# A weight look-up by ScalarE's masks and VectorE's predicated copies, and reciprocal sums spread by DMA

### Which function is being tuned?

```python
def _L0_attn_ref(x, wq, wk, wv, wo):
    ...
    for each chunk of 128 keys:
        exp_new = exp(scores - new_max[..., None])
        new_sum = scale_prev * s + exp_new.sum(axis=-1)
        new_out = scale_prev[..., None] * o + einsum('bhqk,bhkd->bhqd', exp_new, vc)
    out = o / s[..., None]
    return out @ wo

def _L0_ffn_ref(x, lut, gate_idx, up_idx, down_idx):
    # each index matrix holds integers from 0 to 15, 688 x 256 or 256 x 688
    gate = x @ lut[gate_idx].T
    up = x @ lut[up_idx].T
    return (silu(gate) * up) @ lut[down_idx].T

x = x + _L0_attn_ref(xn, ...) + _L0_ffn_ref(xn, ...)
```

### What does the change do?

For a table value j, before, VectorE compares the indices with j and adds hit x lut[j] to the weights. Now ScalarE writes Relu(index + 1 - j), which is not zero where the index is at least j, and VectorE copies lut[j] over the weights where that mask is not zero, for j = 1 to 15 in rising order. ScalarE also converts the indices to bf16 and fills the weights with lut[0], which GpSimd filled with zeros before. The masks have three buffers, and ScalarE writes them two look-up steps ahead of VectorE.

For query tiles 4 to 7 of each group the entries T45/T56/T67/T78 are gone. Their reciprocals (128 x 4) go by DMA to DRAM and come back with a second DMA in all partitions; the product with them reads them in another order of axes.

```diff
-ENTRIES = BLOCKS + TT
+BY_DMA = 4
+ENTRIES = BLOCKS + BY_DMA
...
+MASKS = 3
+LOOK_UPS = 2 * (LUT - 1)
...
-M53 V41 T45 T44 O3 V42 V43 E52 E53 L L T50 M60 S60
+M53 V41 T44 O3 V42 V43 E52 E53 L L T50 M60 S60
...
-E62 E63 T56 O4 V53 M70 T55 S70
+E62 E63 O4 V53 M70 T55 S70
...
-V63 V64 V65 E72 L T67 L L T66 E73 P0 P1 T70 L V66 P2 R7 T71 T72 P3 P4 T73 V70 V71 T74 L
-V72 V73 T75 T76 O6 L L L L P5 T78 T77 V74 V75 L P6 V76 V77 L P7 P8 P9 O7 L
+V63 V64 V65 E72 L L L T66 E73 P0 P1 T70 L V66 P2 R7 T71 T72 P3 P4 T73 V70 V71 T74 L
+V72 V73 T75 T76 O6 L L L L P5 T77 V74 V75 L P6 V76 V77 L P7 P8 P9 O7 L
...
-        rbc = ra.tile("rbc", [P, BANK], F32)
+        rbc = ra.tile("rbc", [P, 2, BANK], F32)
...
-        hit = ra.tile("hit", [P, 2, PIECE // 2], BF16)
+        from_on = ra.tile("from_on", [P, MASKS, PIECE // 2], BF16)
...
+            def spread_sums(g):
+
+                for u in range(BY_DMA, TT):
+                    k, odd = spread_no(g, u), u % 2
+                    if k > 1:
+                        sp.wait_ge(r_in[odd], 16 * (k - 1))
+                    sp.wait_ge(rc, g * TT + u + 1)
+                    sp.dma_start(sums[odd], rsum[:, u % 2, :]).then_inc(r_out[odd], 16)
+                    sp.wait_ge(r_out[odd], 16 * k)
+                    sp.wait_ge(onorm, g * TT + u - 1)
+                    sp.dma_start(rbc[:, odd, :], sums[odd:odd + 1].rearrange("a q h -> a (q h)").broadcast_to([P, P * HG])
+                                 ).then_inc(r_in[odd], 16)
...
-            pool.memset(w0[:], 0.0).then_inc(s_pool, 1)
+            pool.iota(below_i[:], [[-1, LUT]], base=1, channel_multiplier=0).then_inc(s_below, 1)
+            pool.wait_ge(s_below, 1)
+            pool.tensor_copy(below[:], below_i[:]).then_inc(s_below, 1)
...
+            def index_masks(g, n):
+
+                if n == 0:
+                    act.wait_ge(s_idx, (g + 1) * 16)
+                    if g > 0:
+                        act.wait_ge(s_mask, g * LOOK_UPS)
+                    act.activation(idxb[:], idx_st[:], ACT.Copy).then_inc(s_idxb, 1)
+                    act.wait_ge(s_idxb, g + 1)
+                    act.wait_ge(s_lut, 16)
+                    act.wait_ge(s_below, 2)
+                    act.activation(w0[:, g * PIECE:(g + 1) * PIECE], idxb[:], ACT.Identity, scale=0.0,
+                                   bias=lut_sb[:, 0:1]).then_inc(s_first, 1)
+                m = n + 2
+                if m == 2 * LUT or m == 2 * LUT + 1:
+                    return
+                if m >= 2 + MASKS:
+                    act.wait_ge(s_piece, g * LOOK_UPS + m - 1 - MASKS)
+                elif g > 0:
+                    act.wait_ge(s_piece, g * LOOK_UPS)
+                cols = slice(m % 2 * (PIECE // 2), (m % 2 + 1) * (PIECE // 2))
+                act.activation(from_on[:, m % MASKS, :], idxb[:, cols], ACT.Relu,
+                               bias=below[:, m // 2:m // 2 + 1]).then_inc(s_mask, 1)
...
-                if n == 0:
-                    dve.wait_ge(s_idx, (g + 1) * 16)
-                    dve.tensor_copy(idxb[:], idx_st[:]).then_inc(s_idxb, 1)
-                    dve.wait_ge(s_idxb, g + 1)
-                    compare(0)
-                dve.wait_ge(s_piece, g * (4 * LUT) + 2 * n + 1)
-                dve.scalar_tensor_tensor(out=piece, in0=hit[:, half, :], scalar=lut_sb[:, j:j + 1], in1=piece,
-                                         op0=ALU.mult, op1=ALU.add).then_inc(s_piece, 1)
-                if n + 1 < 2 * LUT:
-                    compare(n + 1)
+                if j == 0:
+                    return
+                dve.wait_ge(s_mask, g * LOOK_UPS + n - 1)
+                if j == 1:
+                    dve.wait_ge(s_first, g + 1)
+                else:
+                    dve.wait_ge(s_piece, g * LOOK_UPS + n - 3)
+                dve.copy_predicated(piece, from_on[:, n % MASKS, :].bitcast(I16),
+                                    lut_sb[:, j:j + 1].broadcast_to([P, PIECE // 2])).then_inc(s_piece, 1)
...
-                        dve.tensor_tensor(on[:], ps[:, O_BANK, :], rbc[:], ALU.mult).then_inc(onorm, 1)
+                        if u < BY_DMA:
+                            dve.tensor_tensor(on[:], ps[:, O_BANK, :], rbc[:, u % 2, :], ALU.mult).then_inc(onorm, 1)
+                        else:
+                            by_head = rbc[:, u % 2, :].rearrange("p (q h) -> p h q", h=HG)
+                            dve.tensor_tensor(on[:].rearrange("p (h q) -> p h q", h=HG),
+                                              ps[:, O_BANK, :].rearrange("p (h q) -> p h q", h=HG), by_head,
+                                              ALU.mult).then_inc(onorm, 1)
```

More of the change, by code:

```diff
@@ L13 @@
 I32 = mybir.dt.int32
+I16 = mybir.dt.int16
 U32 = mybir.dt.uint32
@@ L127 @@
 M52 T43 L O2 V40 E52 M53 V41 S53
-L T45 V42 T44 S60
+L V42 T44 S60
 V43 L E53 T50 M60 T51 S61
@@ L131 @@
 E61 V52 L L M62 T53 M63 E62 S63
-E63 L O4 T54 V53 L T56 L M70 S70
+E63 L O4 T54 V53 L L M70 S70
 T55 T60 E70 L S71
@@ L135 @@
 M72 L L E71 R6 V60 V61 E72 T63 T64 V62 M73 S73
-L O5 L E73 T65 T67 L V63 L P0 V64 T66 T70 L P1 P2 V65 V66 T71 T72 R7 P3 L L V70 P4
-T73 T74 V71 O6 L V72 V73 L L T75 T76 V74 P5 T78 L T77 P6 V75 V76 V77 P7 P8 L P9 O7 L
+L O5 L E73 T65 L V63 L P0 V64 T66 T70 L P1 P2 V65 V66 T71 T72 R7 P3 L L V70 P4
+T73 T74 V71 O6 L V72 V73 L L T75 T76 V74 P5 L T77 P6 V75 V76 V77 P7 P8 L P9 O7 L
 """
@@ L187, in sem @@
             return ctx.enter_context(nc.semaphore(name))
-        SIZE = {F32: 4, F32R: 4, I32: 4, U32: 4, BF16: 2}
+        SIZE = {F32: 4, F32R: 4, I32: 4, U32: 4, BF16: 2, I16: 2}
         class Region:
@@ L224, in two_layers @@
         iota_i = keep.tile("iota_i", [P, TT, E], I32)
+        below_i = keep.tile("below_i", [P, LUT], I32)
+        below = keep.tile("below", [P, LUT], F32)
         lut_sb = keep.tile("lut_sb", [P, LUT], F32)
@@ L350, in two_layers @@
         sc, nm, ex, rc = sem("sc"), sem("nm"), sem("ex"), sem("rc")
+        r_out, r_in = [[sem(f"r_{way}{odd}") for odd in range(2)] for way in ("out", "in")]
         tr, tr_h, tr_l, tr_r = sem("tr"), sem("tr_h"), sem("tr_l"), sem("tr_r")
@@ L355, in two_layers @@
         s_lut, s_idx, s_idxb, s_piece = sem("s_lut"), sem("s_idx"), sem("s_idxb"), sem("s_piece")
+        s_below, s_first, s_mask = sem("s_below"), sem("s_first"), sem("s_mask")
         w0_h, w0_l = sem("w0_h"), sem("w0_l")
@@ L379, in two_layers, with spread_no @@
         block = ctx.enter_context(nc.Block())
+        sums = nc.dram_tensor("sums", (2, P, HG), F32, kind="Internal").ap()
+        SPREAD = [(g, u) for g in range(G) for u in range(BY_DMA, TT)]
+        def spread_no(g, u):
+            odd = u % 2
+            return sum(1 for a, b in SPREAD if b % 2 == odd and (a, b) <= (g, u))
         shares = nc.dram_tensor("shares", (E, T), BF16, kind="Internal").ap()
@@ L633, in _ @@
                 sp.dma_start(idx_st[:], idx0[g]).then_inc(s_idx, 16)
+                spread_sums(g - 1)
+            spread_sums(G - 1)
             sp.wait_ge(ya, G * TT + 1)
@@ L901, in group @@
                         projected(g, PROJECTIONS + st[1])
+                    elif st[0] == "L":
+                        index_masks(g, st[1])
                     elif st[0] == "W":
@@ L932, in group @@
                             n = g * TT + key[0]
-                            if n > 0:
-                                act.wait_ge(onorm, n)
-                            act.activation(rbc[:], src, ACT.Copy).then_inc(tr_r, 1)
+                            if n > 1:
+                                act.wait_ge(onorm, n - 1)
+                            act.activation(rbc[:, key[0] % 2, :], src, ACT.Copy).then_inc(tr_r, 1)
             for c in range(PROJECTIONS):
@@ L942, in _ @@
                 group(g)
-            act.wait_ge(s_piece, G * 4 * LUT)
+            act.wait_ge(s_piece, G * LOOK_UPS)
             for n in range(4, 6):
@@ L1180, in group @@
                         n = g * TT + u
-                        dve.wait_ge(tr_r, n + 1)
+                        if u < BY_DMA:
+                            dve.wait_ge(tr_r, g * BY_DMA + u + 1)
+                        else:
+                            dve.wait_ge(r_in[u % 2], 16 * spread_no(g, u))
                         dve.wait_ge(pvb, g * BLOCKS + BLOCK_NO[(u, u)] + 1)
@@ L1196, in _ @@
                     transposed(0, 1)
-            dve.wait_ge(s_pool, 5)
+            dve.wait_ge(s_pool, 4)
             dve.wait_ge(s_lut, 16)
@@ L1520, in turn_block @@
                     else:
-                        pe.wait_ge(tr_r, before * TT + old[0] + 1)
+                        pe.wait_ge(tr_r, before * BY_DMA + old[0] + 1)
                 if is_block(key):
```

### Where does the old version spend its time?

The page is one execution under the profiler, slowest core; times in us unless marked ns, Lnnn a source line. Parts: engine busy times, 40 slices in busy tenths (PEclk is TensorE's granted clock), DMA queues, the critical chain, the costliest instruction groups (busy, mean ns, idle before and its releaser), DMA issues. The chain is left out here.

```text
span 740.7 us, 11661 instructions
## 1 busy us (share of the span) xinstructions
PE 690.4 (93%) x4316; PEld 505.9 (68%) x4320; DVE 583.5 (79%) x1086; ACT 377.5 (51%) x795; POOL 209.2 (28%) x232
## 2 busy tenths in 40 slices
PE   7999999899999899999899979999987989899896
PEld 4888878788888788888788757888754443333225
DVE  7669998889998689998899996459677968778403
ACT  2565554455553555553755534346531455566673
POOL 6124111362312133212321113817135711111120
PEclk9999999999999999999999999999999999999999
DMA  5200010100010100000000004400979200000001
GB/s 199 79 1 1 1 37 2 60 2 0 3 35 1 61 1 1 1 1 1 1 1 1 0 1 120 109 0 35 204 172 227 48 3 1 3 3 1 2 1 58
DMA packets 14104, 27.36 MB, mean 37 GB/s; under 512 B 1832, under 2 KB 6952, under 8 KB 13920
## 3 DMA queue, kind: packets, MB, share of 16 engines
q1 hardware_dynamic: 13616, 24.25, 12.5%
q0 software_dynamic: 432, 2.36, 1.5%
HBM read 24.66 MB, written 4.21 MB: 39 GB/s over the span
## 5 line engine op out<-in xcount | busy, mean ns | idle before, releaser
L930 ACT ACTIVATE pth<-ps 128x512 fp32r<-128x512 f32 x144 | 82.8, 597 | 90.8 <-PE ps L1532 69.9
L916 ACT ACTIVATE prob<-ps,nmin 128x128 f32<-128x128 f32 (+7 forms) x128 | 94.0, 742 | 47.9 <-DVE nmin L1165 47.4
L739 POOL CAST oh<-on 128x512 fp32r<-128x512 f32 x32 | 27.3, 854 | 312.5 <-DVE on L1185 312.5
L1124 DVE SCALAR_TENSOR_TENSOR w<-hit,lut_sb,w 128x576 f32<-128x576 bf16 x128 | 110.1, 860 | 1.5
L1302 DVE TENSOR_REDUCE low<-ps 128x1 f32<-128x512 f32 (+3 forms) x192 | 95.8, 550 | 19.0 <-PE ps L1415 18.8
L1176 DVE TENSOR_TENSOR ptl<-ps,pth 128x512 fp32r<-128x512 f32 x144 | 95.7, 682 | 15.2 <-ACT pth L930 15.0
L1039 ACT ACTIVATE pt<-ps 128x512 f32<-128x512 f32 (+3 forms) x192 | 81.4, 497 | 43.1 <-PE ps L1415 42.2
L1165 DVE TENSOR_REDUCE nmin<-ps 128x1 f32<-128x640 f32 (+6 forms) x88 | 88.8, 1018 | 11.7 <-PE ps L1415 11.4
L1532 PE MATMUL ps<-ident,prob 128*128 128x128 f32 x576 | 81.7, 274 | 2.6 <-DVE ptl L1176 2.3
L1532 PEld LDWEIGHTS ps<-ident,prob 128*128 128x128 f32 x576 | 66.2, 140 | 14.4 <-DVE ptl L1176 6.9
L1415 PE MATMUL ps<-qs,ks 99*128 99x512 bf16 (+3 forms) x192 | 58.7, 336 | 10.5 <-DMA qs<-rows 6.2
(11 more groups left out here) (219 smaller groups left out, 1567.7 us busy)
## 6 DMA issues: line engine op xcount, KB each, us to landing
qs<-scratch SPq DMA_DIRECT2D x24, 128.0 KB, 8.8
ks<-scratch SPq DMA_DIRECT2D x24, 128.0 KB, 10.0
wq_st<-wqk SPq DMA_DIRECT2D x4, 640.0 KB, 4.3
idx_st<-idx SPq DMA_DIRECT2D x4, 576.0 KB, 4.9
wo_st<-wo SPq DMA_DIRECT2D x4, 512.0 KB, 3.3
share<-shares SPq DMA_DIRECT2D x4, 512.0 KB, 6.8
acc<-x SPq DMA_DIRECT2D x2, 512.0 KB, 4.4
w_st<-w SPq DMA_DIRECT2D x1, 1024.0 KB, 6.2
```

The costliest lines, as they stand in the source:

```text
L739: pool.tensor_copy(oh[:, u % 2, :], on[:]).then_inc(osplit, 1)
L916: ins = act.activation(probabilities(i, h), unit_scores(i, h0)[:, k, :, :], ACT.Exp, scale=-1.0, bias=nmin[:, i % 2, h:h + 1], accum_out=s ...
L930: act.activation(pth[:, b % PT_RING, :], src, ACT.Copy).then_inc(tr_h, 1)
L1124: dve.scalar_tensor_tensor(out=piece, in0=hit[:, half, :], scalar=lut_sb[:, j:j + 1], in1=piece, op0=ALU.mult, op1=ALU.add).then_inc(s_pie ...
```

### How long did it take before?

| | |
|---|---|
| median of 3 runs | 743.36 us |
| the profiled execution, its time | 742.41 us |
| its span in the trace | 740.7 us |
| TensorE busy | 690.4 us (93%) |
| VectorE busy | 583.5 us (79%) |
| ScalarE busy | 377.5 us (51%) |
| GpSimd busy | 209.2 us (28%) |
| granted TensorE clock, mean | 0.995 of full speed |

### What was expected?

In the first layer's attention VectorE was taken to limit the last stretch and TensorE, by little, the rest. 17 us of TensorE's time, plus 6 for transposes, less 5 for masks, made 18 us, so 725 us, range 712 to 740.

### Faster or slower?

Change in run time: +1.6%.

The changed kernel took 755.01 us (median of 4 runs, 751.88 to 755.95) against 742.90 us for the kernel before in runs beside it (740.88 to 751.65): 1.016 times as long, 95% interval 1.013 to 1.020. The profiled execution has a span of 752.8 us.

What follows compares the result with a forecast made beforehand.

Steps and rivals of the forecast that it cites:

- ScalarE's masks are off the path; I charge 5 us: First layer's attention: some 113 masks, together 76 us on ScalarE, are off the path but delay copies; 5 us charged.
- The rival: ScalarE, waiting for VectorE before masks, blocks copies TensorE needs: 0.3 us at 120 look-ups, 756 us; slower by over 2%: 0.06.
- VectorE limits the last stretch, and its relief is worth most of 17 us: End of first layer's attention, VectorE busy 58.41 of 60 us; 17 us taken from TensorE's idle time and matmuls only looking busy.
- about the same again: First layer's attention: matmuls whose ends only look busy hold about as much as TensorE's idle 10 us and 6.7 us.
- The relief of VectorE: First layer's attention: 0.44 us off each of 121 look-ups, about 53 us off VectorE.
- The predicated copy: Look-up on VectorE: 0.77 us for 576 columns, estimated from 682 ns for a plain tile operation of 512 columns.
- A mask: Look-up on ScalarE: about 0.67 us each, scaled from 598 ns for 512 columns.
- The reciprocals by DMA: First layer's attention: TensorE loses 64 transposes, 9.7 us busy and 2.2 us idle, counted as 6 us; DMAs priced at nothing.

### Why was the prediction wrong?

The forecast was 725 us, 18 us faster; measured were 755 us, 12 us slower. **The main cause:** ScalarE takes its work in order, and with three mask buffers filled two look-up steps ahead it may write a mask only when VectorE has done the copy of the step before. Where VectorE has put that copy behind two minima, the mask blocks the exponentials that need those minima, and TensorE stands still. ScalarE waited 31.2 us for copies, at 25 masks, over the whole execution. With the masks written one step ahead instead of two, and nothing else changed, that wait was 4.5 us and the kernel took 0.983 (0.978 to 0.988) of the time before instead of 1.016 (1.013 to 1.020), about 24 us less (0.033 x 743). With the wait taken away and the masks left two steps ahead (VectorE reads the indices as its mask, so ScalarE's masks wait for no copy) it took 0.996 (0.994 to 0.998). With two buffers, two steps ahead, ScalarE waited 112.7 us for copies and the ratio was 1.107.

**"ScalarE's masks are off the path; I charge 5 us" failed.** It priced the masks by ScalarE's free time, 39.54 busy of 80 us, and not by what waits behind them. The wait cost between about 14 us, by the kernel whose masks waited for no copy (740.71 us), and about 24 us, by the one a step ahead, in which the masks also stand elsewhere in ScalarE's order. Beyond it, the masks' mere presence cost something in ScalarE's order. A kernel that wrote all masks with no copy to wait for took 13.9 us more than one that wrote none, on the same chip (740.71 and 726.85 us). Both kernels had one wait that the edits brought in, before the indices of group 2 (2.8 and 2.7 us), so the difference is not that wait. In their traces 7.2 us of it lies at the changes of group and 7.8 us elsewhere. How large the cost is with the masks at another place stays open: the kernel with the masks one step ahead, which has no such added wait, lies 2.4 us above the one with no masks by the ratios, whose intervals overlap, and 8.6 us above it in the profiled attention, in an execution that was the slowest of its four.

**The rival named the right mechanism and was given too little.** It let ScalarE wait for VectorE in front of the copies that TensorE needs, at 0.3 us for each of 120 look-ups, 756 us. The time came out there, in part by luck, as the loss has another form and is not even. 95 of 120 masks waited for no copy, and four of the 31 intervals from one query tile to the next grew by 12.08 us together, as much as the whole kernel lost, while the other 27 cancelled. What was blocked were exponentials above all (TensorE's matmuls waited 15.7 us for them instead of 1.9 us), and the chance of 0.06 was too small for a wait that is plain in the order of the steps: a mask before an exponential, its copy behind the minima.

**VectorE limits the last stretch, and its relief is worth most of 17 us: the size held, for a kernel without the masks.** Without masks, but with all predicated copies and the reciprocals by DMA, the kernel took 726.85 us against 743.07 us, 16.2 us less. Of that, 1.8 us is what the reciprocals by DMA gain alone. A part of the 17 us, "about the same again" in matmuls that only look busy, stood on no row, so the agreement is in part luck. In the traces 3.7 us of 15.9 us lie in the last stretch, between the casts of tile 3 and tile 7 of the last group (60.39 us before, 56.66 us without masks), and the rest before it.

**The sizes of the terms.** The relief of VectorE was put at 53 us and its busy time fell by 42.3 us (583.5 to 541.2), which holds 16 x 0.39 = 6.3 us more for the product that was left out of the sum. The predicated copy takes 860 ns by the group's mean, as long as the multiply-add at 855 to 860 ns, and not the 770 ns estimated from a 512-column operation; and the product with the strided reciprocals, 16 times, takes 0.39 us more than the plain one. A mask takes 773 ns instead of 670. The Trainium skill, "ScalarE: Activation LUTs", section "What ACT_TABLE_LOAD costs", gives 280 ns + 0.833 ns per element where the bias is a column of SBUF, and 186 ns + 0.833 ns without one; for 576 columns that makes, as an estimate, 760 and 666 ns, and the trace agrees with a median of 775 ns for the mask, which has such a bias. The 598 ns for a copy of 512 columns, from which I had scaled, has none.

**The reciprocals by DMA were put at 6 us and free otherwise.** Alone they gained 1.8 us (0.995 to 1.000 of the time before). The second DMA landed 4.1 us after its issue in the changed kernel (median), and no product waited for it in the trace. The direction held; the size was a third.

**TensorE's clock does not start the loss, but it may carry a part of it.** Its mean over the profiled execution fell from 0.995 to 0.980 of full speed. After a 2.07 us stall in group 3 the granted clock in 428 to 432 us was 0.63, a mean of the two levels of 1.2 and 2.4 GHz, with pairs of 512-column matmuls at 0.99 to 1.05 us instead of 0.62. After the equally long stall in group 1 it stayed at 1.00 (208 to 220 us), so it is not shown that the stall brings the lower clock. Nor does the loss need it: the query tile with this stall took 3.43 us more than before in group 1, with a mean clock of 1.00, and 3.59 us more in group 3, with 0.82. The profiled kernel with the reciprocals alone had 0.985, the one whose masks wait for no copy and the one a step ahead had 0.984, and none was slower than the kernel before. But a lower clock is not free: among 19 executions of the kernel before, the two with a mean of 0.995 took 740.1 and 740.5 us, and the five with 0.988 took 743.4 to 747.2 us. The changed kernel's fastest execution (0.985) took 751.9 us, 7.2 us more than the one of the kernel before at 0.986 (744.6 us, the chips may differ). So as an estimate some 5 of the 12 us went by way of the clock. The 24 us between two steps ahead and one hold such a part too (0.977 to 0.985 against 0.984 to 0.995).

### What carries over to other kernels?

Work moved to an engine with idle time brings its waits into that engine's order: for each new wait, look at what stands behind it, and at what stands before its releaser on the other engine. A producer that runs k steps ahead through b buffers waits for the consumer's step b - k back, so with b = 3 the kernel with the lead k = 1 took about 24 us less than with k = 2, and b = 2 with k = 2 cost 9 per cent more; more lead without more buffers tightens the coupling. To price moved work, run the kernel once without it: that run (727 us) and the real one (755 us) bracket what scheduling can still win, and with the masks one step ahead the kernel stood between them (0.983 of the time before, 731 us on the scale of the 743 us).

### What did the runs show of the hardware?

A predicated copy of 576 f32 columns under a 16-bit mask, with one broadcast value as its source, took a median of 807 ns (783 at least); the multiply-add with a bf16 and an f32 source took the same to within 5 ns by the mean. It is no cheaper form.

The product of 512 columns that reads its second operand at a stride of 4 f32 took 1048 to 1100 ns against 673 to 692 ns with dense operands, 1.57 times by the medians (1072 and 681). The Trainium skill, "SBUF — State Buffer", section "Specifications (TRN2)", says that SBUF has lines of 16 bytes and that accesses which move to a new line each time pay; the trace agrees, as 4 f32 are 16 bytes. No run varied the stride, so the cause is not shown here.
